# Mixture-of-experts stage of a fused transformer kernel: tiles of 256 rows with the first weight matrix stationary, in place of tiles of 128 rows with the rows stationary

### What is the reference?

```python
def reference(x, Wq, Wk, Wv, Wo, gamma, beta, router_w, w1, w2):
    x = x + layernorm(attention(layernorm(x)))   # causal, 16 heads, residual and layernorm inside
    return x + layernorm(ffn(layernorm(x)))

def ffn(x):                                      # xt: 4096 rows of 128
    probs = softmax(xt @ router_w)               # over 8 experts
    top_p, top_i = top_k(probs, 2)
    for e in range(8):
        gate_e = sum(where(top_i == e, top_p, 0), axis=-1)
        hidden = gelu(xt @ w1[e])                # 128 -> 512
        out = out + gate_e[:, None] * (hidden @ w2[e])   # 512 -> 128
    return out
```

### Which lines change?

A tile has 256 rows, and there are 39 tiles. The ring of row buffers has 4 places of 256 rows. The first layer's weights are the stationary operand and the transposed rows the moving one, so that the hidden layer comes out with its units on partitions; the transposes of the hidden layer and their copies out of PSUM are gone, and gelu writes the operand of the second layer directly. VectorE copies the high and low parts of the tile's first matrix into one of two places ahead of each tile. The second layer has one bank of PSUM for its two halves. Each tile has two scalings and two indirect stores. The first 8 tiles run in the turns of the last two batches' tail, and 16 tiles in place of 24 of half the size are taken before the table of the later ones is there.

```diff
 
-    CAP = N + P
-    TILES = K * NT + NE
-    RING = 8
-
-
-    EARLY = 3 * RING
+    ROWS = 2 * P
+    CAP = N + ROWS
+    TILES = K * N // ROWS + NE - 1
+    RING = 4
+
+
+    EARLY = 4 * RING
     LATE = TILES - EARLY
-    assert EARLY <= K * T * (B - 3) - NE
+    LOOP_END = TILES // RING * RING
+    assert EARLY * ROWS <= K * T * (B - 3) * P - NE * (ROWS - 1)
     REC = D + 4
...
-        gT_hi = sb("gT_hi", [P, 2, P], F32R)
-        gT_lo = sb("gT_lo", [P, 2, P], F32R)
-        hid = sb("hid", [P, 2, F])
-        hidT = sb("hidT", [P, 2, F])
-        yo = v_sb[:].rearrange("p t c -> p (t c)")[:, 0:RING * D].rearrange("p (k d) -> p k d", k=RING)
+        got = sb("got", [P, RING, 2, REC])
+
+        gT = wv_hi[:].rearrange("p (s i r) -> p s i r", s=2, i=2)
+        w1_e = wqk_hi[:].rearrange("p i c -> p (i c)").rearrange("p (s i f) -> p s i f", s=2, i=2)
+        hidT = sb("hidT", [P, 2, NF, ROWS])
+        yo = v_sb[:].rearrange("p t c -> p (t c)")[:, 0:RING * ROWS].rearrange("p (k t d) -> p k t d", k=RING, t=2)
...
-        up_bank, out_bank, rows_bank = (SC[0][:, 0], SC[0][:, 1]), (SC[1][:, 1], A), SC[1][:, 0]
+
+        out_bank, rows_bank = A[:, 0:2 * D], PT0[:, 0:ROWS]
...
-            def load_tiles(it, first):
-                rows = table_values(row_of[0:1, at(it, RING, RING)], NE * CAP + (SPARE - NE) * P,
-                                    "a tile's rows are in its expert's region or the spare tiles after the last")
-                for k in range(RING):
-
-                    if not first:
-                        sp.wait_ge(back_st[k], 16 * it)
-                    sp.dma_start(got[:, k, :], sent[bass.ds(rows[k], P), :]).then_inc(got_ld[k], 16)
+            def load_tiles(it, n=RING):
+                rows = table_values(row_of[0:1, at(it, RING, n)], NE * CAP + (UNUSED - 1) * ROWS,
+                                    "a tile's rows are in its expert's region or the unused tiles' after the last")
+                for k in range(n):
+
+                    if not (isinstance(it, int) and it == 0):
+                        sp.wait_ge(back_st[k], 32 * it)
+                    sp.dma_start(got[:, k], sent[bass.ds(rows[k], ROWS), :].rearrange("(t p) c -> p t c", p=P))\
+                        .then_inc(got_ld[k], 16)
...
-            def rows_T(n, k, it, first):
+            def rows_T(n, k, it, dst):
                 pe.wait_ge(got_ld[k], 16 * (it + 1))
-                if not first:
+                if not (isinstance(n, int) and n < 2):
                     pe.wait_ge(sem("g_split"), n)
-                nc.tensor.transpose(rows_bank[:, 0:P], got[:, k, 0:D], ident[:]).then_inc(sem("gT_mm"), 1)
-
-            def up(n, k, e, first):
-
+                for t in range(2):
+                    last = nc.tensor.transpose(dst[:, t * P:(t + 1) * P], got[:, k, t, 0:D], ident[:])
+                last.then_inc(sem("gT_mm"), 1)
+
+            def up(n, s):
+
+                pe.wait_ge(sem("w1_e"), n + 1)
                 pe.wait_ge(sem("g_split"), n + 1)
-                if not first:
-                    pe.wait_ge(sem("gelu"), n - 1)
-                c = bass.ds(e, F)
-                product3(up_bank[k % 2][:, :], gT_hi[:, k % 2, :], gT_lo[:, k % 2, :], w1h[:, c], w1l[:, c])\
-                    .then_inc(sem("up_mm"), 1)
-
-            def hidden_T(n, k, first):
-                pe.wait_ge(sem("gelu"), n + 1)
-                if not first:
-                    pe.wait_ge(sem("hidT_sb"), n)
+                if not (isinstance(n, int) and n < 2):
+                    pe.wait_ge(sem("gelu"), 2 * n - 2)
                 for c in range(NF):
-                    last = nc.tensor.transpose(PT0[:, c * P:(c + 1) * P], hid[:, k % 2, c * P:(c + 1) * P], ident[:])
-                last.then_inc(sem("hidT_mm"), 1)
-
-            def down(n, k, e, first):
-                pe.wait_ge(sem("hidT_sb"), n + 1)
-                if first:
+                    fs = slice(c * P, (c + 1) * P)
+                    last = product3(SC[s][:, c // 2, c % 2 * ROWS:(c % 2 + 1) * ROWS],
+                                    w1_e[:, s, 0, fs], w1_e[:, s, 1, fs], gT[:, s, 0, :], gT[:, s, 1, :],
+                                    start=(c % 2 == 0))
+                    if c % 2 == 1:
+                        last.then_inc(sem("up_mm"), 1)
+
+            def down(n, s, e):
+                pe.wait_ge(sem("gelu"), 2 * n + 2)
+                if isinstance(n, int) and n == 0:
                     pe.wait_ge(sem("att_done"), B)
                 else:
-                    pe.wait_ge(sem("yo_done"), n - 1)
+                    pe.wait_ge(sem("yo_done"), n)
                 w2_e = w2f[:, bass.ds(e, F)]
-                for c in range(NF):
-                    last = mm(out_bank[k % 2][:, 0:D], hidT[:, k % 2, c * P:(c + 1) * P],
-                              w2_e[:, c * D:(c + 1) * D], start=(c == 0), stop=(c == NF - 1))
+                for t in range(2):
+                    for c in range(NF):
+                        last = mm(out_bank[:, t * D:(t + 1) * D], hidT[:, s, c, t * P:(t + 1) * P],
+                                  w2_e[:, c * D:(c + 1) * D], start=(t == 0 and c == 0), stop=(c == NF - 1),
+                                  skip_group_check=True)
                 last.then_inc(sem("out_mm"), 1)
 
-            def tile_step(it, k, e):
+            def ahead_step(it, k):
 
                 n = it * RING + k
-                first, last = isinstance(n, int) and n == 0, isinstance(n, int) and n == TILES - 1
-                hidden_T(n, k, first)
-                if not last:
-                    up(n + 1, (k + 1) % RING, e[k + 2], first)
+                if not (isinstance(n, int) and n + 1 >= TILES):
+                    up(n + 1, (k + 1) % 2)
+                if isinstance(n, int) and n == 0:
+                    pe.wait_ge(pt0_sb, NP * B)
                 if not (isinstance(n, int) and n + 2 >= TILES):
-                    rows_T(n + 2, (k + 2) % RING, it + (k + 2) // RING, False)
-                if not first:
-                    down(n - 1, (k - 1) % RING, e[k], isinstance(n, int) and n <= 2)
-                if last:
-                    down(n, k, e[k + 1], False)
-
-            def ring(it):
-                e = experts(it * RING, RING + 2)
-                for k in range(RING):
-                    tile_step(it, k, e)
+                    rows_T(n + 2, (k + 2) % RING, it + (k + 2) // RING, rows_bank)
+
+            def ring(it, n=RING):
+                e = experts(it * RING, n)
+                for k in range(n):
+                    ahead_step(it, k)
+                    down(it * RING + k, k % 2, e[k])
...
 
@@ -620,28 +625,29 @@
                 pe.wait_ge(sem("ffn_ld"), 16 * (NE + 1))
                 pe.wait_ge(sem("early_ok"), 1)
                 pe.wait_ge(exp_done[1], NP * B)
-                rows_T(0, 0, 0, True)
-                rows_T(1, 1, 0, False)
-                up(0, 0, experts(0, 2)[1], True)
+                rows_T(0, 0, 0, SC[1][:, 0, 0:ROWS])
+                rows_T(1, 1, 0, SC[1][:, 1, 0:ROWS])
+                up(0, 0)
 
             def epilogue_tile(b, j):
 
+                n = (b - B) * RING + j // 2
                 if j == 0:
-                    offsets[:] = experts((b - B) * RING, RING + 2)
-                tile_step(b - B, j, offsets)
+                    offsets[:] = experts((b - B) * RING, RING)
+                if j % 2 == 0:
+                    ahead_step(b - B, j // 2)
+                else:
+                    down(n, j // 2 % 2, offsets[j // 2])
...
@@ -783,7 +789,10 @@
                     if not there(b):
                         if b == B + 1 and j == NP - 1:
                             late_table(0)
-                        tile_step((b - B) * RING + j, j)
+                        if j == 0:
+                            w1_at[:] = experts((b - B) * RING + 2, RING)
+                        if j % 2 == 0:
+                            tile_step((b - B) * RING + j // 2, j // 2, w1_at[j // 2])
...
-            def split_rows(n, k):
+            def experts(first, n):
+
+                return list(nc.values_load_multi_w_load_instructions(
+                    expert_of[0:1, at(first, 1, n)], engines=[mybir.EngineType.DVE], min_val=0,
+                    max_val=(NE - 1) * F,
+                    skip_runtime_bounds_check_because="the table's entries are clamped to the last expert")[1])
+
+            w1_at = []
+
+            def expert_weights(s, e):
+
+                v.tensor_copy(w1_e[:, s, 0, :], w1_hi_f[:, bass.ds(e, F)])
+                v.tensor_copy(w1_e[:, s, 1, :], w1_lo_f[:, bass.ds(e, F)]).then_inc(sem("w1_e"), 1)
+
+            def split_rows(n, s, src):
 
                 dve.wait_ge(sem("gT_mm"), n + 1)
-                v.tensor_copy(gT_hi[:, k % 2, :], rows_bank[:, 0:P]).then_inc(sem("g_h"), 1)
+                v.tensor_copy(gT[:, s, 0, :], src).then_inc(sem("g_h"), 1)
                 dve.wait_ge(sem("g_h"), n + 1)
```

(232 more changed lines are left out.)

### What did one profiled run look like?

The page is one execution under the profiler, slowest core; times in us unless marked ns, Lnnn a source line. Parts: engine busy times, 40 slices in busy tenths (PEclk is TensorE's granted clock), DMA queues, the critical chain, the costliest instruction groups (busy, mean ns, idle before and its releaser), DMA issues.

```text
span 811.6 us, 19170 instructions
## 1 busy us (share of the span) xinstructions
PE 744.9 (92%) x5936; PEld 611.6 (75%) x5937; DVE 620.8 (76%) x2357; ACT 526.5 (65%) x1739; POOL 266.9 (33%) x397
## 2 busy tenths in 40 slices
PE   4999999999999999999999999999888779999965
PEld 3777777878778787877877777787667668888941
DVE  4678898988889898888988888898957555555526
ACT  4777777777777777777777777777645434444415
POOL 3014443233231323323232332323125544344425
PEclk9999999999999999999999999999979999999978
DMA  7410000000000000000000000000011221222146
GB/s 189 148 42 8 7 15 21 12 18 21 9 21 12 18 17 19 21 7 22 8 21 15 21 21 8 22 1 23 14 32 58 67 73 57 60 59 59 56 142 189
DMA packets 51623, 33.14 MB, mean 41 GB/s; under 512 B 10960, under 2 KB 48336, under 8 KB 51536
## 3 DMA queue, kind: packets, MB, share of 16 engines
q1 hardware_dynamic: 46608, 22.73, 10.6%
q0 software_dynamic: 4352, 9.05, 3.1%
q10 hardware_dynamic: 576, 0.27, 0.1%
HBM read 19.81 MB, written 12.22 MB: 39 GB/s over the span
## 4 chain that ended last, share of the span: by engine, by line
PE 76%; ACT 7%; DVE 6%; issue 5%; DMA 2%; another core or an unknown queue 2%; DVEq 1%; SPq 1%; POOL 0%; POOLq 0%; ACTq 0%
PE PT1O L411 11%; PE SC L397 8%; PE A L417 6%; PE M L378 5%; PE M L376 5%; PE M L377 5%; PE SC L403 4%; PE PT L581 4%; PE A L592 3%; PE PT L424 3%; PE SC L592 3%; PE SC L400 3%; PE PT1O L428 3%; PE PT L425 3%; PE SC L376 2%
## 5 line engine op out<-in xcount | busy, mean ns | idle before, releaser
L1064 ACT ACTIVATE qk<-M 128x512 f32<-128x512 f32 x128 | 76.4, 597 | 128.5 <-PE M L378 128.5
L1070 ACT ACTIVATE prob<-SC,nmax 128x256 f32<-128x256 f32 x256 | 125.3, 490 | 0.0
L411 PE MATMUL PT1O<-pT,v_sb 128*64 128x256 f32 (+1 forms) x1024 | 112.2, 339 | 13.1 <-issue 8.2
L702 DVE TENSOR_SCALAR prob<-prob,rden 128x256 f32<-128x256 f32 x256 | 101.7, 397 | 9.1
L411 PEld LDWEIGHTS PT1O<-pT,v_sb 128*64 128x64 f32 x1024 | 65.9, 136 | 55.9 <-issue 23.4
L1277 POOL DMA_INDIRECT expert_rows<-v_sb,got x72 | 69.4, 964 | 90.5 <-ACT v_sb L1153 84.2
L1068 ACT ACTIVATE prob<-SC,nmax 128x128 f32<-128x128 f32 x256 | 96.3, 376 | 0.0
L397 PE MATMUL SC<-qk 64*128 64x256 f32 x512 | 90.5, 430 | 0.8 <-ACT qk L1064 0.8
L1008 DVE COPY hidT<-PT 128x512 f32<-128x512 f32 x72 | 49.7, 691 | 54.1 <-PE PT L581 46.5
L1270 POOL DMA_INDIRECT sent_rows<-rec,slot x64 | 63.5, 992 | 72.6 <-DVE slot L858 54.5
L696 DVE TENSOR_REDUCE nmax<-SC 128x2 f32<-128x512 f32 x128 | 87.1, 680 | 0.0
(11 more groups left out here) (182 smaller groups left out, 1854.5 us busy)
## 6 DMA issues: line engine op xcount, KB each, us to landing
got<-sent_rows SPq DMA_DIRECT2D x72, 66.0 KB
w_in<-expert_rows SPq DMA_DIRECT2D x16, 256.0 KB, 3.7
x_in<-L_attn_x SPq DMA_DIRECT2D x16, 128.0 KB, 2.1
w_in<-L_ffn_w SPq DMA_DIRECT2D x1, 2048.0 KB, 12.3
x_res<-L_attn_x SPq DMA_DIRECT2D x16, 128.0 KB, 2.1
w_sb<-L_ffn_w SPq DMA_DIRECT2D x8, 256.0 KB, 4.6
out<-y_out SPq DMA_DIRECT2D x8, 256.0 KB, 2.3
expert_rows<-v_sb,got POOLq DMA_INDIRECT x72
```

The source lines that it names most:

```text
L411: last = mm(O[k * E:(k + 1) * E, cols], v_sb[:, t, h * E:(h + 1) * E], src[:, k, :], start=(t == 0), stop=(t == 1), skip_group_check=True)
L702: v.tensor_scalar(prob[:, par, k, P:3 * P], prob[:, par, k, P:3 * P], rden[:, par, k:k + 1], None, ALU.mult)
L1064: a.activation(qk[:], M[:].rearrange("p (i s) -> p i s", i=2), ACT.Copy).then_inc(qk_sb, 1)
L1070: a.activation(prob[:, par, k, P:3 * P], SC[par][:, k, LATE_Q], ACT.Exp, bias=nmax[:, par, k:k + 1], accum_out=den[:, par, k:k + 1]).then_ ...
```

### How long did it take before?

| | us |
|---|---|
| median of 3 runs | 813.42 (809.64 to 815.01) |
| the profiled execution's own time | 813.45 |
| its span | 811.6 |
| TensorE busy | 744.9 (92%) |
| VectorE busy | 620.8 (76%) |
| ScalarE busy | 526.5 (65%) |
| GpSimd busy | 266.9 (33%) |
| expert stage: first transpose of rows to last product of the second layer | 593.3 to 775.0 |
| its end: last store landed, first results loaded | 781.0, 784.9 |

### What did the forecast say?

The prediction took the four-place ring's reload path to pace the expert stage: 39 tiles at 4.7 us make 184 us, with perhaps 20 for the start and some loop turns 205 against 182, 23 us longer: 836 us, range 806 to 858.

### Faster or slower?

Slower: a run takes 5.0% more time than it did.

| | us |
|---|---|
| before, median of 10 runs | 813.27 (809.53 to 816.23) |
| changed, median of 10 runs | 855.04 (846.0 to 858.84) |
| ratio, 95% interval | 1.0501 (1.0461 to 1.054): slower |
| the changed kernel's profiled execution, its span | 846.79, 844.7 |
| expert stage of the profiled execution, first transpose of rows to last product of the second layer | 593.4 to 808.7, that is 215 (before 593.3 to 777.4, that is 184) |

The attention part is as it was, and the stage begins at the same time. The span grew by 33 us, of which the stage has 31 and the part behind it 2. The stage before is put at its true end here: its last second layer is the first of these two lines, so it ended at 777.4 us and not at the 775.0 of the earlier table. The second line is the last second layer of the changed kernel.

A forecast was written before the change was run, and what follows sets the result against it.

The forecast's parts named there:

- TensorE's work for 256 rows: Expert stage, TensorE: first layer 1.44 us, second layer 2 x 0.89, row transposes 0.22; 3.44 us a tile, 134 us for 39.
- VectorE's copies: Expert stage, VectorE: the weight copies fit beside TensorE's work; no size of their own was given.
- A reload: Expert-stage ring: second layer's end through scalings, stores and load takes 7.4 us; TensorE has 4.9 us to cover it.
- The 2.0 us: Expert-stage ring: added to the 7.4 us path to make two tile periods.
- the load that was put at 2.1 us: Expert-stage ring: loading new rows into a freed place, 2.1 us of the 7.4 us path.
- The start of the stage: Expert stage, first tiles: stores also queue behind GpSimd's sends, costing perhaps 20 us.
- 18 tiles of 4.7: Expert stage: two periods equal 7.4 + 2.0 us, so a tile takes 4.7 us and 39 take 184 us.
- the stage's length: Whole expert stage: 205 us against 182 before, 23 us longer.
- The strongest case against: Expert stage: stores and loads return sooner, TensorE paces at 3.5 us, kernel near 797 us; chance of faster 0.2.

### Why was the prediction right, and where its sizes were off?

The kernel became slower because its ring holds four tiles where it held eight: with eight places, and nothing else changed, it took 799.94 us, 55 us less than the change as it was made and 1.55% less than the kernel before.

The prediction argued in these steps.

- TensorE's work for 256 rows falls from 4.28 us, two tiles of 2.14, to 3.44. Right: with eight places most tiles followed each other by 3.44 us, and the first layer's products by 0.12 us. With it, and with the padding of 768 rows more, the stage took 166 us (593.84 to 759.93 us) in place of 184 before. The change's gain was there, behind the ring.
- VectorE's copies fit beside TensorE. Right: they are two of 0.42 us a tile, and without them the kernel took 852.73 against 855.04 us.
- A reload takes 7.4 us from the end of a tile's second layer, TensorE has 4.9 us of work beside it, so two tiles take 9.4 us. Right in kind, and some 4% short: the path was 7.56 us in a pair of tiles that took 9.91, and the other pairs at the full clock took 9.70 to 9.80. The 2.0 us that were put for the transposes and the second layer of the tile that waits were 2.35 in the chain (699.58 to 701.93 us), and the load that was put at 2.1 us took 2.34. When one store was left out, the path was 6.07 us and two tiles took 8.42.
- The start of the stage costs some 20 us, as stores queue behind GpSimd's sends. Right: the transposes of the tile with number 18 (counted from 0) came 106 us after the first, where 18 tiles of 4.7 and 20 us more give 105. The queue shows on one tile, whose results were scaled at 648.08 us and whose first store began at 653.84, behind four sends: 5.8 us in place of 0.74, after which TensorE stood 5.58 us for the rows of that place. With eight places the same 18 tiles took 86 us (593.84 to 679.40 us), so that the short ring cost about 20 us here and 28 us behind it (100.7 against 72.2 us for twenty tiles).
- Together 23 us were forecast, 836 us. The profiled execution lost 33 us and the median 42, which lies near the upper end of the stated 806 to 858. The term that was too small is the stage's length: 205 us were forecast and 215 measured (the stage before, which the forecast counted as 182 us, took 184, and 2 us more came behind the stage). Seven of the 10 us lie in the last twenty tiles, 100.7 us (699.58 to 800.23 us) in place of 94 at 4.7 each, and four behind them, as the last tile took 8.4 us from its transposes to its last product in place of 4.7. About half of the seven is the path that was put too short; the other half is three pairs of 11.00, 10.90 and 10.33 us (729.03 to 761.26 us). In the first and the third of them the granted clock stood at 0.50 for some 3 us, for which the forecast had no term, and in the second the two stores of a tile began 2.39 us apart (743.91 and 746.30 us) in place of 1.26.
- No step of the forecast has the 8 us between the profiled execution (846.79 us) and the median (855.04 us). The mean granted clock was 0.976 in the first and 0.959 to 0.965 in the five executions nearest the median; they have no trace, so that the clock explains all of the 8 us is not shown.
- The strongest case against, in which stores and loads come back sooner and TensorE paces the tiles at 797 us, did not happen with four places. About that time, 799.94 us, is what eight places gave, and not because stores or loads came back sooner.

A bigger tile adds to the path a second store, 1.26 us, and a second scaling, 0.37. Two other parts hardly changed: 0.74 us from the scalings to GpSimd's first store where a tile of 128 rows had 0.79, and 2.39 us from the last store's start to the reload's issue where it had 2.37. The load of 132 KB took 2.34 us in this chain, and 2.2 in the median, about what the 128 KB loads of x take, 2.1 us. The Trainium skill, "DMA: Bandwidth & Descriptors", section "Anatomy of one DMA", gives a fixed cost of about 2.0 us and 436 GB/s on top for transfers issued by GpSimd; by that, as an estimate, 132 KB take 2.3 us, and the trace's median of 2.2 us agrees, though SyncE issued these loads.

So the ring held as many rows as before, 1024, but in time it shrank. The row transposes run two tiles ahead, so that of four places only two are left to hide a path of 7.56 us, and two tiles of TensorE's work hold 4.9 us for it. With eight places six are left, and TensorE waited for no load of rows; with four it waited 54.3 us, and in the kernel before 1.5 us.

### What carries over to other kernels?

When tiles are made larger and a ring's places fewer, count the places that are left behind the ones in work, and compare their time with the whole path around a place: last read, scaling, store, landing, reload. Most of that path cost the same here for a tile of 256 rows as for one of 128, while half the places were left and TensorE's work for a tile grew only from 2.14 to 3.44 us. The Trainium skill, "DMA: Bandwidth & Descriptors", "Rules for kernel authors", says to issue a transfer early and wait for it late; here this needed more places, and the wait of TensorE for loads went from 54.3 us to none. A circle of waits in which no engine is full (TensorE 14.78 of 20 us, VectorE 6.46, ScalarE 7.11, GpSimd 7.68) was the mark of the short ring here.

### What was not expected of the hardware?

A wait for a load sometimes cost more than its own length. Two tiles of the changed kernel began after a wait of the same length (TensorE's timeline):

```profile
719.25 0.44 PE L573 MATMUL PT<-ident,got 128*128 128x128 f32 x2 [2.52 <-DMA got<-sent_rows]
719.54 2.05 PE L599 MATMUL A<-w_sb,hidT 128*128 x16
...
729.03 0.69 PE L573 MATMUL PT<-ident,got 128*128 128x128 f32 x2 [2.52 <-DMA got<-sent_rows]
729.52 3.15 PE L599 MATMUL A<-w_sb,hidT 128*128 x16
```

Behind the first, the second layer took 2.05 us, behind the second 3.15 us, for the same work. The granted clock by stretch tells which is which: from 700 to 728 us it was 1.00, the higher of its two levels (2.4 GHz), and in the stretch of the slow one a mean of 0.91:

```profile
720.00:740.00 20.00, 15.01 (x117) 14.55 (x115) 5.92 (x16) 7.15 (x16) 7.67 (x8) 0.91 0.17 50
```

Taken finer, it fell between 728 and 729 us, after TensorE had stood from 726.5 us on, was 0.50, the lower level (1.2 GHz), from 729 to 732 us, while TensorE worked, and then rose to 1.00 again. The equal wait before the first of the two tiles had no such fall behind it, and why one had it and the other not is open. The two tiles up to the slow one took 9.78 us, those behind it 11.00 us (729.03 to 740.03 us).

The executions of the changed kernel differ in the same way. The four shortest, 846.0 to 850.9 us, had a mean granted clock of 0.969 to 0.976, and the eight others, 854.8 to 858.8 us, one of 0.958 to 0.965. The changed kernel without the weight copies has a trace of a longer execution, 853.24 us with a mean of 0.961: its last twenty tiles took 104.9 us at a mean clock of 0.92, where those of the profiled changed kernel took 100.7 at 0.97. So some of TensorE's waits may cost twice, in their length and in the clock behind them; how much of the spread of 13 us is the clock was not measured apart.
